# Layer 1's shared experts: each fp32 product replaced by three products of rounded parts, with the routing lists made one group earlier

### What is the reference?

```python
def layer1_ffn(x, xn):
    shared = (silu(xn @ sw1 + sb1) * (xn @ sw3 + sb3)) @ sw2 + sb2      # 512 -> 1408 -> 512
    logits = xn @ gate_w + gate_b                                        # 16 experts
    top, chosen = top2(softmax(logits))
    routed = sum over the two chosen experts e of
        top_e * ((silu(xn @ w1[e]) * (xn @ w3[e])) @ w2[e] + b2[e])      # 512 -> 704 -> 512
    return x + shared + routed
```

### What was edited?

Each operand of the shared experts' products (the weights, `xn`, and the hidden tiles) is split in a rounded high part, written by ScalarE, and a rounded low part, the difference, written by VectorE. Every product becomes three: high by high, high by low, low by high, all of the rounded type. Splits of the first weights and of `xn` are issued in the tail of the mixer before; the others follow the hidden tiles. The places are made after group 0, the lists are transposed ahead of tile 9, the bias product is accumulated in the bank of the second down projection, the gathered rows of expert 0 are turned ahead of the third down projection, and the fence is gone. The loads of the shared weights get other slots and times.

```diff
-    fence = sem("fence")
-    stage = {"tensor": 0, "vector": 0, "scalar": 0, "gpsimd": 0}
-    def stage_end(e, name):
-        stage[name] += 1
-        e.drain().then_inc(fence, 1)
-        e.wait_ge(fence, 4 * stage[name])
...
-    LOADS += [(f"s{g}_{n}", (1 + 3 * g + j) % 8, f"L1_ffn_s{n}", g)
-              for g in range(3) for j, n in enumerate(("w1", "w3", "w2"))]
+    LOADS += [(f"s{g}_{n}", slot, f"L1_ffn_s{n}", g)
+              for g, n, slot in ((0, "w1", 1), (0, "w3", 2), (1, "w1", 4), (1, "w3", 7), (0, "w2", 1), (2, "w1", 2),
+                                 (2, "w3", 4), (1, "w2", 7), (2, "w2", 1))]
...
-            self.wait(dve, "bias_mm", NT)
-            dve.tensor_copy(self.b2[0:n, 0:P], self.ids_row.bitcast(I32)[0:n, :, 0])
-            dve.tensor_copy(self.b2[0:n, P:2 * P], self.ids_row[0:n, :, 1]).then_inc(self.raised("ids_f"), 1)
+            dve.tensor_copy(self.words[0:n, 0:P], self.ids_row.bitcast(I32)[0:n, :, 0])
+            dve.tensor_copy(self.words[0:n, P:2 * P], self.ids_row[0:n, :, 1]).then_inc(self.raised("ids_f"), 1)
...
-        for i in range(NT):
+        for i, splits in enumerate(FIRST_SPLITS_V):
             output_tile_vector(dve, 4, i, banks[i % 2], finish_plain(dve), lambda i: layer_norm_vector(dve, x, xn, 0, i))
+            for s in splits:
+                sh1_split_vector(dve, s)
...
+                for s in FIRST_SPLITS_S[i - 1]:
+                    sh1_split_scalar(act, s)
             if 1 <= i < NT:
                 turned_scalar(act, TURN[4], i - 1)
+        for s in FIRST_SPLITS_S[NT]:
+            sh1_split_scalar(act, s)
         turned_scalar(act, TURN[4], NT - 1)
+        sh1_split_scalar(act, ("x", NT - 1))
...
+    def splits_of(name):
+        return [(name, k) for k in range(3 if name == "s2_w2" else KT)]
+    _w1, _w3 = splits_of("s0_w1"), splits_of("s0_w3")
+    _xs = [("x", i) for i in range(NT)]
+    FIRST_SPLITS_S = ([], _w1[:3], _w1[3:] + _w3[:2], _w3[2:], _xs[:3])
+    FIRST_SPLITS_V = ([], _w1[:2], _w1[2:], _w3 + _xs)
+    SPLITS = {0: splits_of("s1_w1"), 1: splits_of("s1_w3"), 4: splits_of("s0_w2"), 5: splits_of("s2_w1"),
+              7: splits_of("s2_w3"), 8: splits_of("s1_w2"), 9: splits_of("s2_w2")}
+    SPLIT_NO = {s: i + 1 for i, s in enumerate(_w1 + _w3 + _xs + [s for t in sorted(SPLITS) for s in SPLITS[t]])}
+    sh1_w_high, sh1_w_low = x1.high.then(len(SPLIT_NO)), x1.low.then(len(SPLIT_NO))
+    sh1_hid_high, sh1_hid_low = ls_CT.then(11), ls_h.then(11)
+    HIGH_SLOT = {"s0_w1": 3, "s0_w3": 6, "s1_w1": 5, "s1_w3": 0, "s0_w2": 3, "s2_w1": 6, "s2_w3": 5, "s1_w2": 0, "s2_w2": 3}
+    def sh1_split_tensors(s):
+        if s[0] == "x":
+            t = slice(s[1] * P, (s[1] + 1) * P)
+            return xnT_r[0][:, :, t], xnT_r[1][:, :, t], xnT[:, :, t]
+        c = slice(P, 4 * P) if s[0] in ("s0_w1", "s0_w3") else slice(0, 3 * P) if s[0] in ("s2_w1", "s2_w3") else slice(0, 4 * P)
+        w = weights[s[0]]
+        return wview_r[HIGH_SLOT[s[0]]][:, s[1], c], w.rounded[:, s[1], c], w.view[:, s[1], c]
+    def sh1_split_scalar(act, s):
+        high, _, src = sh1_split_tensors(s)
+        if s[0] == "x":
+            wait_xnT(act, TURN[4], s[1])
+        else:
+            act.wait_ge(weights[s[0]].landed, weights[s[0]].value)
+            if s[0] == "s1_w3":
+                moe1.wait(act, "routed", 1)
+        act.copy(high, src).then_inc(sh1_w_high.sem, 1)
+    def sh1_split_vector(dve, s):
+        high, low, src = sh1_split_tensors(s)
+        dve.wait_ge(sh1_w_high.sem, sh1_w_high.at(SPLIT_NO[s]))
+        dve.tensor_tensor(low, src, high, ALU.subtract).then_inc(sh1_w_low.sem, 1)
+    def wait_split(pe, s):
+        pe.wait_ge(sh1_w_low.sem, sh1_w_low.at(SPLIT_NO[s]))
...
     def experts1_sync(sp):
         sp.wait_ge(x1.q_mm.sem, x1.q_mm.at(x1.tiles))
         load_weight(sp, "gate")
-        for name, waits in (("s0_w1", (out_mm, 4 * NT)), ("s0_w3", (ls_mm.sem, ls_mm.at(6))), ("s0_w2", (ls_mm.sem, ls_mm.at(11))),
-                            ("s1_w1", (ls_mm.sem, ls_mm.at(3 + 2 * KT + VALUE_AT[3] + 1))), ("s1_w3", (ls_mm.sem, ls_mm.at(18))), ("s1_w2", (ls_mm.sem, ls_mm.at(2)))):
+        for name, waits in (("s0_w1", (out_mm, 4 * NT)), ("s0_w3", (ls_mm.sem, ls_mm.at(6))),
+                            ("s1_w1", (ls_mm.sem, ls_mm.at(3 + 2 * KT + VALUE_AT[3] + 1)))):
             sp.wait_ge(*waits)
             load_weight(sp, name)
         sp.wait_ge(ls_hT_mm, NT)
...
             load_expert(sp, n)
         sp.wait_ge(out_normed, 5 * NT)
         sp.dma_start(token_rows[0:TOK, :].rearrange("(p i) d -> p i d", p=P), xn[:, :, :]).then_inc(moe1.raised("rows_out"), 16)
-        for name, waits in (("s2_w1", (out_mm, 5 * NT)), ("s2_w3", (moe1.raised("routed"), moe1.s["routed"].at(1))),
-                            ("s2_w2", (sh1_mm.sem, sh1_mm.at(2 * 4)))):
-            sp.wait_ge(*waits)
+        sp.wait_ge(out_mm, 5 * NT)
+        load_weight(sp, "s1_w3")
+        sp.dma_start(moe1.b2[0:E1, :], A["L1_ffn_b2"]).then_inc(b2_in, 16)
+        sp.wait_ge(sh1_mm.sem, sh1_mm.at(2 * 4))
+        for name in ("s0_w2", "s2_w1"):
             load_weight(sp, name)
-        sp.dma_start(moe1.b2[0:E1, :], A["L1_ffn_b2"]).then_inc(b2_in, 16)
         moe1.list_sync(sp)
+        sp.wait_ge(sh1_mm.sem, sh1_mm.at(2 * 8))
+        for name in ("s2_w3", "s1_w2"):
+            load_weight(sp, name)
+        sp.wait_ge(sh1_down, NT)
+        load_weight(sp, "s2_w2")
         for n in range(3, 3 * E1):
             if n < 8:
                 sp.wait_ge(sh1_down, 3 * NT)
...
         moe1.if_over(sp, lambda e: moe1.rest_sync(e, load_rest))
     def shared_down_tensor(pe, g):
-        w2 = weights[f"s{g}_w2"]
-        pe.wait_ge(w2.landed, w2.value)
-        pe.wait_ge(sh1_v.sem, sh1_v.at(GROUPS[g][-1] + 1))
+        name = f"s{g}_w2"
+        w_high, w_low = wview_r[HIGH_SLOT[name]], weights[name].rounded
+        wait_split(pe, splits_of(name)[-1])
+        pe.wait_ge(sh1_hid_low.sem, sh1_hid_low.at(GROUPS[g][-1] + 1))
+        if g == 1:
+            moe1.wait(pe, "ids_v", 1)
+            moe1.wait(pe, "gatesT", 1)
+            pe.wait_ge(b2_in, moe1.b2_value)
         for i in range(NT):
+            bank = banks[SH_DOWN[i]]
             if g == 0:
                 if i:
                     moe1.wait(pe, ("slots", "over", "gatesT")[i - 1], 1)
             else:
                 pe.wait_ge(sh1_add, NT * (g - 1) + i + 1)
-                if g == 2:
-                    moe1.wait(pe, "bias_v", i + 1)
+            if g == 1:
+                pe.matmul(bank[:, :], moe1.gatesT[0:E1, i * P:(i + 1) * P], moe1.b2[0:E1, :], start=True, stop=False)
             for n, t in enumerate(GROUPS[g]):
-                s = pe.matmul(banks[SH_DOWN[i]][:, :], sh1_hid[t % 8][:, i * P:(i + 1) * P], w2.view[:, t % 4, :],
-                              start=(n == 0), stop=(n == len(GROUPS[g]) - 1))
+                high, low = (z[t % 8][:, i * P:(i + 1) * P] for z in (sh1_high, sh1_low))
+                pe.matmul(bank[:, :], high, w_high[:, t % 4, :], start=(n == 0 and g != 1), stop=False)
+                pe.matmul(bank[:, :], high, w_low[:, t % 4, :], start=False, stop=False)
+                s = pe.matmul(bank[:, :], low, w_high[:, t % 4, :], start=False, stop=(n == len(GROUPS[g]) - 1))
             s.then_inc(sh1_down, 1)
     def sh1_bank(t):
...
         moe1.route_tile(pe, NT - 1, "gate", banks[4]).then_inc(moe1.raised("routed"), 1)
         for j in range(2):
             half_tile(j, 1).then_inc(sh1_mm.sem, 1)
+        def split_tile(t, name, bank):
+            j = (t % 4) * P
+            w_high, w_low = wview_r[HIGH_SLOT[name]], weights[name].rounded
+            order = [(w, xnT_r[z], k) for k in range(KT) for w, z in ((w_high, 0), (w_high, 1), (w_low, 0))]
+            for n, (w, z, k) in enumerate(order):
+                s = pe.matmul(bank[:, :], w[:, k, j:j + P], z[:, k, :], start=(n == 0), stop=(n == len(order) - 1))
+            s.then_inc(sh1_mm.sem, 1)
         for g, tiles in enumerate(GROUPS):
-            w1, w3 = weights[f"s{g}_w1"], weights[f"s{g}_w3"]
-            pe.wait_ge(w1.landed, w1.value)
-            pe.wait_ge(w3.landed, w3.value)
+            if g == 0:
+                wait_split(pe, ("x", NT - 1))
             for t in tiles:
                 if t == 0:
                     continue
                 if t >= 2:
                     pe.wait_ge(sh1_a.sem, sh1_a.at(t - 1))
-                project_into(pe, banks[sh1_bank(t)][:, :], w1.view, (t % 4) * P, P, lambda k: xnT[:, k, :]).then_inc(sh1_mm.sem, 1)
+                if t == 9:
+                    moe1.list_tensor(pe, banks[SH_DOWN[0]])
+                if t in (4, 8):
+                    wait_split(pe, splits_of(f"s{g}_w1")[-1])
+                split_tile(t, f"s{g}_w1", banks[sh1_bank(t)])
                 if t >= 2:
                     pe.wait_ge(sh1_v.sem, sh1_v.at(t - 1))
```

(79 more changed lines are left out.)

### What did one profiled run look like?

How to read it: one execution, slowest core, us unless ns; L and a number is a source line. 1 busy time by engine, 2 the same in 40 slices (tenths; PEclk the granted TensorE clock), 3 DMA queues, 4 the chain that set the end, 5 groups by cost and what they waited for, 6 DMA issues and landing times.

```text
span 1829.0 us, 27628 instructions
## 1 busy us (share of the span) xinstructions
PE 1776.8 (97%) x10939; PEld 1273.4 (70%) x10939; DVE 847.7 (46%) x1927; ACT 664.4 (36%) x1458; POOL 235.9 (13%) x317
## 2 busy tenths in 40 slices
PE   7999999999999999898999999999999999899998
PEld 5677777777745545556999975767655544699997
DVE  4234443343334555433666655655534511355554
ACT  3333343333213226323555544544433200233333
POOL 0100000000004002422111022111101201111112
PEclk9999999999999999999999999999999999999999
DMA  6011011011131002206999940101311500699883
GB/s 238 24 70 47 24 47 47 24 47 70 64 136 66 24 21 72 96 21 244 381 387 389 373 139 30 36 30 59 138 71 46 213 24 2 260 335 329 325 322 106
DMA packets 43663, 245.84 MB, mean 134 GB/s; under 512 B 5785, under 2 KB 6289, under 8 KB 20480
## 3 DMA queue, kind: packets, MB, share of 16 engines
q1 hardware_dynamic: 31248, 215.91, 31.2%
q0 software_dynamic: 7664, 19.68, 3.8%
q10 hardware_dynamic: 4608, 8.33, 1.2%
HBM read 228.29 MB, written 16.13 MB: 134 GB/s over the span
## 4 chain that ended last, share of the span: by engine, by line
PE 92%; DVE 2%; issue 2%; ACT 1%; DMA 1%; POOL 1%; SPq 0%; POOLq 0%; DVEq 0%; ACTq 0%
PE bank L248 30%; PE bank L624 27%; PE bank L254 7%; PE bank L767 3%; PE bank L795 3%; PE bank L1843 3%; PE bank L1845 3%; PE bank L1844 3%; PE bank L2989 2%; PE bank L721 2%; PE bank L714 2%; PE bank L1409 1%; PE bank L1335 1%; PE bank L1800 1%; POOL ids L1754 1%
## 5 line engine op out<-in xcount | busy, mean ns | idle before, releaser
L624 PE MATMUL bank<-split 128*128 128x512 f32 x2196 | 540.0, 398 | 1.4 <-ACT arena L650 1.4
L624 PEld LDWEIGHTS bank<-split 128*128 128x128 f32 x2196 | 402.0, 188 | 131.1 <-issue 21.4
L248 PE MATMUL bank<-arena,weights 128*128 128x128 f32 (+1 forms) x1992 | 245.9, 283 | 11.9 <-DMA weights<-in_L_xattn_w_kv 8.9
L248 PEld LDWEIGHTS bank<-arena,weights 128*128 128x128 f32 x1992 | 232.9, 192 | 26.3 <-issue 14.3
L248 PE MATMUL bank<-normed,weights 128*128 128x512 f32 (+1 forms) x592 | 246.0, 575 | 2.3 <-ACT normed L448 2.3
L248 PEld LDWEIGHTS bank<-normed,weights 128*128 128x128 f32 x592 | 113.3, 193 | 128.8 <-issue 123.8
L738 DVE TENSOR_REDUCE small<-bank 128x1 f32<-128x512 f32 x64 | 43.9, 686 | 166.1 <-PE bank L714 166.1
L775 ACT COPY normed<-bank 128x512 f32<-128x512 f32 x128 | 68.8, 591 | 127.2 <-PE bank L767 127.2
L254 PE MATMUL bank<-weights,arena 128*128 128x512 f32 x224 | 103.4, 613 | 1.1 <-issue 0.9
L656 DVE COPY arena<-bank 128x512 f32<-128x512 f32 x76 | 52.4, 689 | 111.8 <-PE bank L624 111.8
L650 ACT COPY arena<-bank 128x512 f32<-128x512 f32 x76 | 44.6, 587 | 153.3 <-PE bank L624 116.5
(11 more groups left out here) (344 smaller groups left out, 2453.7 us busy)
## 6 DMA issues: line engine op xcount, KB each, us to landing
weights<-in_L_ffn_re_w SPq DMA_DIRECT2D x62, 1024.0 KB, 10.4
weights<-in_L_w SPq DMA_DIRECT2D x20, 1408.0 KB, 12.4
arena<-in_ctxT SPq DMA_DIRECT2D x24, 1024.0 KB, 4.9
arena<-in_L_w SPq DMA_DIRECT2D x12, 1408.0 KB, 7.6
weights<-in_L_w_full SPq DMA_DIRECT2D x10, 1280.0 KB, 10.1
weights<-in_L_ffn_sw SPq DMA_DIRECT2D x9, 1024.0 KB, 4.9
expert_out<-arena ACTq DMA_DIRECT2D x31, 256.0 KB, 8.3
arena<-in_L_w_full SPq DMA_DIRECT2D x6, 1280.0 KB, 10.3
```

What stands on the lines that cost most here:

```text
L248: s = pe.matmul(out, w[:, k, j0:j0 + m], rhs(k), start=(k == 0), stop=(k == KT - 1))
L624: s = pe.matmul(bank[:, :], still, moving, start=(n == 0), stop=(n == len(order) - 1))
```

### What were the times without the change?

| | before |
|---|---|
| time, median of 3 runs | 1832.23 us (1828.73 to 1833.91) |
| time of the profiled execution | 1830.86 us |
| its span | 1829.0 us |
| PE busy | 1776.8 us, 97% of the span |
| DVE, ACT, POOL busy | 847.7, 664.4, 235.9 us |
| share of PE in the chain that ended last | 92% |
| shared experts, first half tile of tile 0 to expert 0 | 1447.85 to 1574.79 us |
| granted clock in the three shared down projections | 0.92, 1.00, 0.81 |
| mean of one 128 x 512 split in the routed experts | ACT 640 ns (high part), DVE 685 ns (low part) |
| mean of one silu and one product of a shared tile | ACT 687 ns, DVE 751 ns |

### What was expected?

TensorE was taken as the bound of the shared stage: 26.1 us from cheaper products and 4.1 us of waits made a ceiling of about 30 us, less 4 us for new waits, giving 1806 us, range 1799 to 1817 us.

### Faster or slower?

The kernel now needs 1.6% less time.

The changed kernel takes 1801.27 us (median of 4 runs, 1798.54 to 1803.01), beside 1830.48 us for the kernel before in the same comparison (median of 4 runs, 1825.66 to 1833.91). The ratio is 0.9841, with a 95% interval of 0.9814 to 0.9868. That is a gain of about 29 us; 1806 us was forecast, with 1799 to 1817 as the range.

The account below looks back on a forecast made before the run.

Parts of the forecast that it names:

- That TensorE bounds the stage: From tile 0's second half at 1447.85 us to expert 0 at 1574.79 us, TensorE is idle only about 4 us.
- ScalarE's and VectorE's new splits: Shared tiles: about 3.9 and 4.2 us of new work per tile fit in about 5.5 us of TensorE.
- The strongest way to the other side: Waits of 2 us in each of 11 tiles, 10 us in mixer's tail, products at 0.25 us: about 1838 us; slower 0.03.
- The price of the products: Shared stage: 248 fp32 passes, 110.9 us, become 372 rounded products, 84.8 us, removing 26.1 us, all on the path.
- the lower clock: Two of three shared down projections, at 0.92 and 0.81: part of the 110.9 us, might be won back on top.
- The waits: 0.78 and 1.14 us around bias and lists, 1.33 at the fence, 0.87 for expert 0's turned rows: 4.1 us go.
- The allowance for new waits: 4 us taken off for waits at the stage's start, the earlier list read and expert 1's weights.
- the ceiling of 30.2: Shared stage: largest gain, about 30 us, from 26.1 us of cheaper products and 4.1 us of removed waits.

### Why was the prediction right, and where two of its terms were off?

**The main cause is the cheaper product, and it is shown.** Before, an fp32 product of 512 columns shows as two passes 0.431 us apart, 0.863 us in all; after, three rounded products take 3 x 0.228 to 0.230 us, 0.69 us. There are 124 such products, and TensorE runs without a gap in this stage after the change. With the rounded products alone, in the old order, the kernel took 1806.97 us beside 1829.68, a gain of 22.7 us. With the new order alone and fp32 products it took 1823.26 us, a gain of 6.4. The sum is 29.1 us, and the whole change gave 29.2 (1830.48 to 1801.27 us), so within the 2 to 5 us to which these gains are known nothing else is needed to explain it.

**That TensorE bounds the stage, right.** The prediction said that ScalarE's and VectorE's new splits (about 3.9 and 4.2 us a tile) fit into the 5.5 us that TensorE needs for 24 products. After the change TensorE has no idle row from tile 0's second half to expert 0. With a fourth product added everywhere the kernel took 1828.48 us, 27.2 us more than with three, against 28.3 to 28.5 expected from 124 x 0.228 to 0.230. By the stages the rise is 26.5 us, and most of the 1.8 us missing is a lower clock in and behind the places that the three-product kernel had in its profile (0.92 and 0.94) and the four-product kernel had not (1.00). The strongest way to the other side, some 2 us of wait in each tile, did not happen. (Its terms, 22 and 10 us of waits and 8.2 us for rounded products at 0.25 us, add up to about 1842 us, and not to the 1838 that was written.)

**The price of the products, over-sized.** The prediction took 110.9 us of busy time for the 248 fp32 passes, less 84.8 us for 372 rounded products, and wrote 26.1 us as the products' share. But two of the three down projections before ran at a granted clock of 0.92 and 0.81, so their busy time holds clock loss that cheaper products do not remove: the third spanned 12.95 us before, and with only the order changed the same 24 passes took 10.31 us. At the full clock the products are worth 124 x 0.863 - 372 x 0.230 = 21.4 us, so this term was 4.7 us too large. Where both kernels have the new order, the stage is 121.04 us with fp32 and 99.10 us with rounded products, 21.9 us apart. The prediction knew of the lower clock, and then counted it into the wrong term.

**The waits, right in size, and the clock comes with them.** The four waits of 0.78, 1.14, 1.33 and 0.87 us, 4.1 us together, are gone. The new order alone, with fp32 products, gave 5.9 us in the stage, because clock came with the waits: the third down projection went from 12.95 to 10.31 us and the first from 14.93 to 13.74, 3.8 us together. Against that, tile 0's second half and tiles 1 to 7 ran 1.7 us slower in that run (53.27 us for 51.60), with a clock of 0.94 in tiles 4 to 7, and the second down projection with the bias products took 18.64 us for 17.78, the wait left out, 0.9 us more. The rest, the places above all, gave 0.5 us; together that is the 5.9 but for rounding. With the old order put back around the rounded products the same four waits came back to the hundredth of a us, and the third down projection stretched from 8.3 to 11.3 us at a clock of 0.74. The fence's own part is 2.49 us: 1.33 of waiting, 0.88 for the turned rows to be copied, and 0.3 of starting up again.

**The allowance for new waits, wrong in kind.** The prediction took 4 us off for waits at the start, at the list read and for expert 1's weights. None of them came: the split of xn's last quarter ended at 1443.5 us while its first reader started at 1446.45, and the stage has no idle row. What did take 2.4 us off the ceiling of 30.2 was on TensorE itself. Tiles 4 to 7 took 23.20 us for 96 products where 0.228 us each makes 21.9, at a clock of 0.94: 1.3 us. And the bias products, now one ahead of each block of the second down projection, cost 4 x 0.4 us more than their passes: a block starts 4.00 us after the one before, where 12 products at 0.228 and two passes at 0.431 make 3.60. With fp32 products in the same order it is 4.69 us where ten passes make 4.31, so it is not the mix of types. As a group of their own, before, the eight passes took 3.88 us where 8 x 0.431 makes 3.45, so 1.2 of these 1.6 us are new. That the allowance of 4 us stood near the 2.4 us that went elsewhere is luck: by it the sum came out at 26 where the stage gave 27.84. Put in the right terms the 27.84 us are 21.4 of cheaper products, 4.1 of waits and 3.8 of clock won back in two down projections, less 1.3 of clock in tiles 4 to 7 and 1.2 for the bias products, with 1 us left in small parts. The total of 1806 us was 4.7 us too high, of which 1.75 us is the kernel before timing lower in the same comparison.

**The experts behind the stage** took 254.2 us before and 254.6 us after. Expert 1 waits 1.24 us after the change, where it waited 1.23 us before, so the weight loads, which still start at the end of the shared experts, added nothing to that wait.

The Trainium skill, page "FP8 and Floating Point Precision", section "TensorE Precision Notes", says that true fp32 is four passes through the array, high by high, high by low, low by high and low by low. The profile lists only two rows for one product. By that rule three of four passes would be 75% of the time; the measured 0.69 of 0.863 us is 80%. The difference fits the fourth product's price: a quarter of an fp32 product is 0.216 us, while a rounded product takes 0.228 to 0.230 us, so four of them, at 0.912 us or more, cost more than the fp32 product that they stand for. The runs say the same: in the same new order the kernel took 1828.48 us with four rounded products and 1823.26 us with fp32 products. Beside the kernel before, at 1829.68 us, the four products look equal only because the new order's gain is in their time.

### What carries over to other kernels?

Where TensorE is the bound and runs fp32 products, three products of rounded parts for one save a fifth of their time, as long as the result can do without the fourth (low by low), the split of both operands fits on the other engines in the time of the products, and the first operands are split in the tail of the stage before. Price such a change from rows at the full clock and keep the clock's share in a term of its own, because cheaper products do not win it back for certain. The third down projection shows it: it ran at 0.81 and 0.74 in the two executions that had the waits of 0.78 and 1.14 us ahead of it, once with fp32 and once with rounded products, and at 1.00 in those with the new order. There, waits of 1.9 us together were followed by 2.6 and 3.0 us of lower clock. The clock behind the places is less regular. Four of the six profiled executions have 0.92 to 0.94 there, in the first down projection or in tiles 4 to 7, and two have 1.00, one with the old order and rounded products and one with four products in the new order. What decides between them was not found.

### What did the runs show of the hardware that was not expected?

**VectorE and GpSimd can hold each other up.** One hidden split of the changed kernel took 3.56 us instead of 0.69. The timelines of GpSimd and of VectorE in that stretch:

```profile
1478.62 5.03 POOL L3274 TENSOR_TENSOR x_tok<-x_tok,rows 128x512 f32<-128x512 f32 x4
```

```profile
1479.21 0.75 DVE L3153 SCALAR_TENSOR_TENSOR arena<-bank,cols,arena 128x512 f32<-128x512 f32 x1 [0.85 <-PE bank L3090]
1480.65 3.56 DVE L3157 TENSOR_TENSOR sh_low_r<-arena,normed_r 128x512 fp32r<-128x512 f32 x1 [0.69 <-ACT normed_r L3237]
1484.13 1.95 DVE L2962 TENSOR_TENSOR slot_r<-weights,slot_r 128x384 fp32r<-128x384 f32 x4
```

The split reads two tensors of on-chip memory and ends 0.56 us after GpSimd's four adds do (1483.65 and 1484.21 us). The product at 1479.21, which takes one of its tensors from a bank, ran in its usual 0.75 us beside the adds. In the run with the fence put back the split took 4.10 us and in the one with four products 2.29 us, and both times it ended 0.56 us after the adds (1486.51 and 1487.07; 1494.77 and 1495.33). The Trainium skill, page "SBUF — State Buffer", section "Who interferes with whom", says that a VectorE instruction with two SBUF inputs contends with a GpSimd instruction that reads SBUF, as its second input comes through the interface they share. The traces agree with that rule. Here the split began while the second of the four adds ran and ended behind the fourth.

Who waits for how long differs. In the run with the rounded products in the old order the adds came earlier, beside weight splits that followed one another without a pause:

```profile
1440.00 6.15 POOL L3279 TENSOR_TENSOR x_tok<-x_tok,rows 128x512 f32<-128x512 f32 x4 [12.80 <-DVE normed L341]
```

```profile
1439.84 5.19 DVE L2970 TENSOR_TENSOR slot_r<-weights,slot_r 128x384 fp32r<-128x384 f32 x4
1444.94 3.56 DVE L2970 TENSOR_TENSOR xnT_r<-normed,xnT_r 128x512 fp32r<-128x512 f32 x4
```

There both lost: the adds took 6.15 us instead of 5.03, and the four weight splits 5.19 us where four of the same size take 1.95 in the rows above, without waiting for the last add. The last split of xn ended at 1448.50 us, 0.5 us ahead of its first reader at 1448.99, where the changed kernel leaves 2.9 us. In no run did it cost TensorE a wait, as VectorE had the slack.

**A product with a 16-row stationary operand among ones of 128 rows costs more than its passes.** This is the bias product. In the kernel after its weight load, and that of the first product behind it, start only with their own products, while the loads of the products that follow run ahead. PEld rows are weight loads:

```profile
1517.69 0.29 PEld L3055 LDWEIGHTS bank<-arena 16*128 16x128 f32 x2 [0.35 <-issue]
1518.74 0.19 PEld L3058 LDWEIGHTS bank<-slot_r,normed_r 128*128 128x128 f32 x1 [0.76 <-issue]
1518.85 0.19 PEld L3059 LDWEIGHTS bank<-slot_r,normed_r 128*128 128x128 f32 x1
```

```profile
1517.69 1.12 PE L3055 MATMUL bank<-arena 16*128 16x512 f32 x2
1518.75 0.50 PE L3058 MATMUL bank<-slot_r,normed_r 128*128 128x512 f32 x1
1519.08 0.40 PE L3059 MATMUL bank<-slot_r,normed_r 128*128 128x512 f32 x1
```

Going in costs about 0.1 us a block and coming out 0.3. It is the same with fp32 products around it, as told above. That it is the height, and not another trait of that product, was not tried.

**The stage starts up to 5 us apart in kernels that share the code ahead of the mixer's tail** (1443.10 to 1448.04 us in six executions), with stretches at a granted clock of 0.77 ahead of it in three of them; the rest of the spread is open. A difference of a few us between two spans is read inside the stage, not from the spans.
